# Experts: TensorE reads the second layer's weights in place, addressed by an expert number in its own register

### What is the reference?

```python
E, TOP_K = (16, 4); F = 4 * D                       # D = 128, 32 x 256 tokens
dist2 = jnp.sum((x[:, :, None, :] - keys) ** 2, axis=-1)
logits = -dist2 + jnp.einsum('bld,ed->ble', x, rw) + rb
topv, topi = jax.lax.top_k(logits, TOP_K)
w = jax.nn.softmax(topv, axis=-1)
hidden = jax.nn.gelu(jnp.einsum('bld,efd->blef', x, w1) + b1, approximate=False)
exp_out = jnp.einsum('blef,edf->bled', hidden, w2) + b2
sel = jnp.take_along_axis(exp_out, topi[..., None], axis=2)
return jnp.sum(w[..., None] * sel, axis=2)
```

### What does the change do?

TensorE loads expert numbers itself, four for the quad and one for the last tile of the quad before, and the second layer's matmuls read their moving operand from the weights of all experts at that number. DVE copies the first layer's 512 columns and the 132 bias columns, in two instructions in place of one. The buffers shrink to 644 columns. TensorE waits once, ahead of the first tile, for all weights and the first copy.

```diff
-        w_t = [carve(WGT) for _ in range(QUAD)]
+        w_t = [carve(WGT - FF) for _ in range(QUAD)]
...
+            def experts_of(n, count):
+
+                return nc.values_load_multi_w_load_instructions(tile_ei[0:1, bass.ds(n, count)], engines=[mybir.EngineType.PE],
+                                                                min_val=0, max_val=EXPERTS - 1,
+                                                                skip_runtime_bounds_check_because="it counts 15 comparisons")[1]
+
+            def own_weights(expert, at, n):
+                return weights[:, bass.ds(expert, 1), at:at + n].rearrange("p o w -> p (o w)")
+
...
-            def down(p, i):
+            def down(p, i, expert):
                 n = QUAD * p + i
                 pe.wait_ge(hid_ready, n + 1)
                 ge(pe, y_ready, n - 1)
                 for k in range(FT):
-                    last = nc.tensor.matmul(y_tps[i % 2], hid[i % 2][:, k, :], w_t[i][:, FF + k * D:FF + (k + 1) * D],
+                    last = nc.tensor.matmul(y_tps[i % 2], hid[i % 2][:, k, :], own_weights(expert, FF + k * D, D),
                                             start=k == 0, stop=k == FT - 1)
                 last.then_inc(y_full, 1)
 
             def quad(p, first, last):
+                expert = experts_of(QUAD * p, QUAD)
+                before = None if first else experts_of(QUAD * p - 1, 1)[0]
                 for i in range(QUAD):
...
                     up(p, i)
                     if i > 0:
-                        down(p, i - 1)
+                        down(p, i - 1, expert[i - 1])
                     elif not first:
-                        down(p - 1, QUAD - 1)
+                        down(p - 1, QUAD - 1, before)
 
             pe.wait_ge(slots_known, 1)
+            pe.wait_ge(weights_loaded, N_WGT)
+            pe.wait_ge(w_ready, 1)
             transpose_slots(0, 0)
             pairs(pe, quad, SLOT_TILES // QUAD)
-            down(SLOT_TILES // QUAD - 1, QUAD - 1)
+            down(SLOT_TILES // QUAD - 1, QUAD - 1, experts_of(SLOT_TILES - 1, 1)[0])
...
-                nc.vector.tensor_copy(w_t[i], weights[:, bass.ds(expert, 1), :].rearrange("p o w -> p (o w)")).then_inc(w_ready, 1)
+                own = weights[:, bass.ds(expert, 1), :].rearrange("p o w -> p (o w)")
+                nc.vector.tensor_copy(w_t[i][:, 0:FF], own[:, 0:FF])
+                nc.vector.tensor_copy(w_t[i][:, FF:], own[:, 2 * FF:]).then_inc(w_ready, 1)
```

More of the change, by code:

```diff
@@ L1284, in quad @@
                         last_ = nc.scalar.activation(hid[i % 2][:, m, :], h_ps[i % 2][:, m, :], ACT.Gelu,
-                                                     bias=w_t[i][:, 2 * FF + m:2 * FF + m + 1])
+                                                     bias=w_t[i][:, FF + m:FF + m + 1])
                     last_.then_inc(hid_ready, 1)
@@ L1777, in take_results @@
                 ge(dve, y_sent[i], 16 * p)
-                nc.vector.tensor_tensor(y_t[i], y_tps[i % 2], w_t[i][:, 2 * FF + FT:], ALU.add).then_inc(y_ready, 1)
+                nc.vector.tensor_tensor(y_t[i], y_tps[i % 2], w_t[i][:, FF + FT:], ALU.add).then_inc(y_ready, 1)
             def quad(p, first, last):
```

### Where does the old version spend its time?

How to read it: one execution, slowest core, us unless ns; L and a number is a source line. 1 busy time by engine, 2 the same in 40 slices (tenths; PEclk the granted TensorE clock), 3 DMA queues, 4 the chain that set the end, 5 groups by cost and what they waited for, 6 DMA issues and landing times. The chain is left out here.

```text
span 3476.2 us, 63689 instructions
## 1 busy us (share of the span) xinstructions
PE 2789.0 (80%) x17755; PEld 2205.2 (63%) x17850; DVE 2473.6 (71%) x4901; ACT 1875.9 (54%) x4680; POOL 1784.3 (51%) x1502
## 2 busy tenths in 40 slices
PE   6889889998799999957777777777776299999950
PEld 4666666666588888745555555555555199999950
DVE  3666666666623243359998999899999477777779
ACT  3665665656544444357666666566665055555530
POOL 1121111111144354358899999889999344444431
PEclk9999999999999999979999999898988599999975
DMA  9222222222000000023343343234333422222235
GB/s 239 82 81 81 81 81 81 81 81 81 1 1 0 0 0 0 0 113 152 124 164 118 119 167 122 116 124 163 118 120 121 150 62 62 64 63 63 65 105 166
DMA packets 261188, 314.17 MB, mean 90 GB/s; under 512 B 23519, under 2 KB 230507, under 8 KB 252816
## 3 DMA queue, kind: packets, MB, share of 16 engines
q1 hardware_dynamic: 244240, 278.90, 24.5%
q0 software_dynamic: 16896, 34.64, 2.9%
HBM read 192.80 MB, written 113.31 MB: 88 GB/s over the span
## 5 line engine op out<-in xcount | busy, mean ns | idle before, releaser
L883 PE MATMUL ps<-arena,cst 128*128 128x256 f32 x2048 | 564.0, 424 | 239.2 <-DVE arena L1500 238.2
L883 PEld LDWEIGHTS ps<-arena,cst 128*128 128x128 f32 x2048 | 410.2, 208 | 375.1 <-DVE arena L1500 319.2
L1964 POOL TENSOR_TENSOR arena<-arena 128x1024 f32<-128x1024 f32 x256 | 598.3, 2358 | 24.5 <-DVE ps L1490 16.6
L1490 DVE TENSOR_TENSOR_SCAN ps<-ps,arena 128x1024 f32<-128x1024 f32 x256 | 585.6, 2287 | 27.0 <-POOL arena L1964 24.8
L1284 ACT ACTIVATE arena<-ps,arena 128x128 f32<-128x128 f32 x1088 | 310.5, 369 | 321.5 <-PE ps L999 321.5
L2053 POOL DMA_INDIRECT results<-arena x272 | 272.9, 1003 | 316.8 <-DVE arena L1778 192.1
L1223 ACT ACTIVATE ps<-arena 128x255 f32<-128x255 f32 x1024 | 426.0, 462 | 0.8
L1860 POOL TENSOR_TENSOR qT<-arena 128x512 fp32r<-128x512 f32 x64 | 81.5, 1274 | 560.5 <-ACT arena L1053 560.5
L1059 ACT ACTIVATE arena<-ps,arena 128x128 f32<-128x128 f32 (+1 forms) x1024 | 346.4, 429 | 20.8 <-DVE arena L1326 20.8
L999 PE MATMUL ps<-arena 128*128 128x128 f32 x2176 | 294.2, 279 | 40.4 <-DVE arena L1754 38.6
L1326 DVE TENSOR_REDUCE arena<-ps 128x4 f32<-128x512 f32 (+1 forms) x256 | 245.0, 957 | 104.4 <-PE ps L670 95.5
(11 more groups left out here) (206 smaller groups left out, 5482.7 us busy)
## 6 DMA issues: line engine op xcount, KB each, us to landing
arena<-bc_rows SPq DMA_DIRECT2D x64, 2048.0 KB, 7.9
gathered<-arena SPq DMA_DIRECT2D x130, 544.0 KB, 6.5
arena<-gathered SPq DMA_DIRECT2D x272, 68.0 KB, 1.8
arena<-results SPq DMA_DIRECT2D x16, 1024.0 KB, 5.3
results<-arena POOLq DMA_INDIRECT x272
arena<-L_attn_x SPq DMA_DIRECT2D x32, 128.0 KB, 2.2
x_tok<-arena SPq DMA_DIRECT2D x32, 128.0 KB, 2.0
late<-x_tok SPq DMA_DIRECT2D x16, 256.0 KB, 2.7
```

The costliest lines, as they stand in the source:

```text
L883: last = nc.tensor.matmul(y_ps[h], ident, hc[q % RING_OUT][:, s, :], start=False, stop=quad == QUADS - 1 and s == SG - 1)
L1490: nc.vector.tensor_tensor_scan(dA_ps[q % 2].rearrange("p s l -> p (s l)"), dA_ps[q % 2].rearrange("p s l -> p (s l)"), dBu[q % RING_IN].re ...
L1964: nc.gpsimd.tensor_tensor(dBu[q % RING_IN], b_all[j][:, SG * quad:SG * (quad + 1), :], du_s[:, h, :].unsqueeze(1).to_broadcast([P, SG, SEQ ...
```

### What were the times without the change?

| | |
|---|---|
| time, median of 3 | 3476.95 us (3476.12 to 3484.95) |
| profiled execution | 3478.0 us, span 3476.2 us |
| expert tiles, within the span | about 2776 to 3352 us |
| TensorE matmul busy | 2789.0 us (80%) |
| DVE busy | 2473.6 us (71%) |
| DVE weight copy, L1754 | 272 times, 760 ns each |
| first-layer matmuls, L999 | 2176 records, idle before them 40.4 us, of which 38.6 us until DVE's L1754 |
| second-layer matmuls, L1008 | 2176 records, idle before them 0.3 us |

### Did it help?

Run time went up by 3.1%.

The changed kernel takes 3594.29 us, median of 4 (3586.91 to 3603.29), against 3478.51 us before (4 runs); the ratio is 1.0308, with a 95% interval of 1.0273 to 1.0343. It is slower by 116 us and lies within the stated range, though 42 us above the predicted 3552 us.

The account below looks back on a forecast made before the run. The prediction took a loop between TensorE, the busiest engine, and DVE as the bound. Loads less hiding and copy gain, 68 x (1.3 - 0.2 - 0.1) = 68 us, plus 7 us of arithmetic, gave 3477 + 75 = 3552 us, range 3495 to 3620.

Parts of the forecast that it names:

- What bounds the loop: Tile loop: TensorE (93% busy) and DVE (79%) set 8.41 us per group, with one TensorE gap of 0.58 us.
- The shorter copy: DVE's copy ahead of the third tile, 1156 to 644 columns: about 0.1 us less per group, 7 us in 68 groups.
- The 0.14 us in it for a second copy instruction: DVE's copy in two instructions: the second gives back some 0.14 us of the 0.24 us saved by 512 fewer columns.
- Most of DVE's saving was slack: DVE in the tile loop: beyond about 0.1 us per group, the rest of its saving was to be slack.
- The price of the loads: TensorE's queue at each group's start, ahead of the transposition: loading four expert numbers, then one, put at 1.3 us.
- 0.2 us hidden: Part of the 1.3 us of TensorE's loads per group taken as hidden behind queued matmuls: 0.2 us.
- The address arithmetic: TensorE, four times per tile at 51 ns: 55 us if fully exposed, a tenth to a fifth counted, 7 us.
- The strongest way to no slowdown: TensorE's queue runs ahead, hiding loads and arithmetic behind matmuls; only the shorter copy counts: 3470 us; chances faster 0.08, same 0.12.

### Why the direction was right and the size short

The cause of the slowdown is TensorE's register loads, which stand at the head of every group of four tiles, where TensorE had no gap, and stop it: 1.42 us of idle time stand there in the changed kernel, and none in the kernel before. Shortening the loads alone, by moving the list of expert numbers three words, took the tile loop (from the first to the last start of a first-layer matmul) from 675.1 to 617.1 us; before the change it was 570.4. With one number loaded ahead of the loop and used for all tiles, so that neither loads nor address arithmetic were left in it, the loop took 559.3 us: the two together cost 115.8 us, and the rest of the change gains 11.1.

- What bounds the loop was said to be TensorE, at 93% busy, with one gap per group that ends on DVE, so that stops of TensorE add to the time. Right: that gap shrank from 0.58 to 0.30 us, and the new one of 1.42 us stands elsewhere and adds to it.
- The shorter copy was put at 0.1 us a group, 7 us in all. Near in size: keeping the long copy cost 8.6 us, and the change without loads and arithmetic in the loop was 11.1 us faster than before. The 0.14 us in it for a second copy instruction stood on no row; DVE's next copy starts 0.48 us behind the start of the weight copy where it started 0.68 us behind it, 0.20 us less. Most of DVE's saving was slack, as forecast: its work fell from 6.6 to 5.8 us a group.
- The price of the loads was put too low: five numbers at 1.3 us, from DVE's 1.03 us for four and 0.53 for two, with 0.2 us hidden, 1.1 us a group or 75 us. The load of four took 1.008 us, as DVE's rows said, but the second instruction for a single number took 0.523 us and not a quarter of one load; the transposition went out only 0.3 us after the loads had ended, and the first layer's weight load 0.20 us late behind it. Against that, only some 0.3 us ran beside earlier matmuls. With the arithmetic, loads cost 115.8/68 = 1.70 us a group.
- The address arithmetic was counted at 7 us, as work of its own on TensorE. That is not how it shows: a second layer takes 0.89 us from its start to the next transposition, with it and without. But its four register instructions a tile hold TensorE's queue up, so that the loads behind them began about 0.5 us later than without them: the loop's branch, the jump that ends a pass on that queue, comes 1.1 us behind the start of the transposition before it, and 0.6 us where the arithmetic was gone. As an estimate that is 68 x 0.5 = 34 us of the 115.8, which leaves some 82 us, or 1.2 us a group, to the loads. No run had the loads without the arithmetic, so the split is not shown.
- The strongest way to no slowdown was a queue of TensorE that runs ahead far enough to hide the loads. It was 0.3 us ahead when a load began, near the 0.2 us assumed, but the nearness is luck in part: by the estimate above it would have been 0.8 without the arithmetic, which the prediction did not connect with the loads.

The Trainium skill (Advanced Engine Details and Errata, Sequencer and Instruction Queues) says that other engine instructions can be read and queued while a control instruction runs. No such overlap shows here for the instructions behind a load: the transposition follows the end of the loads by 0.3 us.

The load's length is itself a matter of where the list starts. Four numbers from an address that divides by 16 bytes took 0.33 us, and with the list moved and nothing else the loop fell from 675.1 to 617.1 us; from other addresses three took 775 ns in one load behind the loop, four 1.0 us and five 1.26 us, about 0.25 us a number. The Trainium skill (Runtime: NRT & Kernel Launch, Instruction fetch mechanics) puts a register load, which it describes as one from HBM, at about 200 ns a register "even for bulk". The list here lies in SBUF. The loads off the boundary come near to that figure; those on it do not, and the measurement decides. The Trainium skill also states 16-byte cachelines of SBUF (Advanced Engine Details and Errata, Memory Cachelines), with which the boundary agrees; that this is the reason, no run shows.

Some 11 us of the measured 116 lie ahead of the loop in the two traces. That part varies between the traces of all these kernels, by up to 25 us at attention's last score matmul, and the change touches nothing in it, so I do not count it to the cause; why it varies, no run shows.

### What carries over to other kernels?

Before work is moved from a copying engine to the bottleneck by giving that engine its own register, price the register loads as stops of that engine: read the load's records on an engine that already does it, count the load instructions as well as the numbers, and add the restart, here 0.3 us from the loads' end to the next matmul. Count also the register instructions that stand ahead of a load on the same queue: beside the matmuls alone they cost nothing here, but they put the load back. Copying 512 columns less was worth 0.13 to 0.16 us a group here, the loads and the address arithmetic cost 1.70. Put a list that is read into registers on a 16-byte boundary for the group that is read, and fetch neighbours in one load: one load of five that began on a boundary, in place of a load of four and a load of one, took 71 us out of the loop.

### What was not expected of the hardware?

- Four address instructions a tile, 46 ns each, cost nothing in the distance between matmuls, but the loop's branch on the same queue came 0.5 us later in a kernel with them than in one without.
- A load of five numbers took 0.58 us where one of four took 1.0 us; the start address, not the count, made the difference: five from off a 16-byte boundary took 1.26 us, and four took 0.33 us once the list had been moved by three words onto one. DVE's own load, off the boundary in every run, cost 0.96 to 1.05 us throughout; whether it falls likewise was not tried.
- Placed behind the transposition, in the gap ahead of the third tile, a load began no earlier than that transposition's weight load, while at the head of a group it stands ahead of the transposition and began 0.3 us before the last weight load had ended. Why the load of one took 0.52 us behind the long load and 0.31 us behind the short one stays open; the 0.52 us began on a boundary and the 0.31 us did not, so the start address does not explain it.
